# Cross-attention scores from float32r products over split keys and queries

### Which function is being tuned?

```python
def _L0_attn_ref(x, ...):            # the state scan
    A_d = jnp.exp(A[None, None] * delta[..., None])
    def step(h, inputs):
        h = Ad_t * h + Bd_t * x_t[..., None]
        y = jnp.einsum('bdn,bn->bd', h, C_t)
        return (h, y)

def _L1_xattn_ref(x, y, Wq, bq, Wk, bk, Wv, bv, W1, b1, W2, b2):
    q = (x @ Wq + bq).reshape(B, N, NUM_HEADS, HEAD_DIM)     # 8, 100, 16, 32
    k = (y @ Wk + bk).reshape(B, M, NUM_HEADS, HEAD_DIM)     # 8, 722, 16, 32
    v = (y @ Wv + bv).reshape(B, M, NUM_HEADS, HEAD_DIM)
    scale = 1.0 / np.sqrt(HEAD_DIM)
    scores = jnp.einsum('bnhd,bmhd->bhnm', q, k) * scale
    attn = jax.nn.softmax(scores, axis=-1)
    out = jnp.einsum('bhnm,bmhd->bnhd', attn, v).reshape(B, N, IMAGE_DIM)
    h = jax.nn.relu(out @ W1 + b1)
    return h @ W2 + b2

x = _layernorm(x + _L0_attn_ref(x, ...))
x = _layernorm(x + _L0_xattn_ref(x, ctx_768, ...))
x = _layernorm(x + _L0_ffn_ref(x, ...))
x = _layernorm(x + _L1_attn_ref(x, ...))
x = _layernorm(x + _L1_xattn_ref(x, ctx_768, ...))
x = _layernorm(x + _L1_ffn_ref(x, ...))
```

### What does the change do?

Keys are split into a high part, rounded to float32r by ScalarE, and a low part, the difference, taken by VectorE inside the state loop. The same is done with the queries after their projection. Both go to memory and come back arranged so that the 128 contracted rows hold two heads, with their high and low key rows; a query tile holds one head's part against both and zeros against the other head. A half of a head's scores is then the sum of two float32r products (high and low query) of 362 columns, in place of one float32 product of 361. Values and keys are computed in alternating order, with three stages each. The query copies of GpSimd are gone; the query tiles are loaded from memory, by eight transfers for a batch.

```diff
-        STG = [SQ[:, :, :].rearrange("p k t -> p (k t)")[:, D * j:D * (j + 1)] for j in range(6)]
+        VSTG, KRAW = ([SQ[:, :, :].rearrange("p k t -> p (k t)")[:, first + n * j:first + n * (j + 1)] for j in range(3)]
+                      for first, n in ((0, D), (3 * D, SH)))
+        KHI, KLO = ([at(19200 + 1086 * w + 362 * j, SH, dt=F32R) for j in range(3)] for w in range(2))
         LATE_STG = [at(6400 + D * j, D) for j in range(6)]
-        kx_dram = nc.dram_tensor("keys", [B, P, KD * S], F32).ap()
+        kz_dram = nc.dram_tensor("split_keys", [B, KD, 2, 2, DH, 2, S], F32).ap()
+        qz_dram = nc.dram_tensor("split_queries", [2, 2, DH, KD, 2, T], F32).ap()
...
+        def item(g):
+
+            b, i = g // NKV, g % NKV
+            if b == B - 1:
+                return (i, None) if i < 2 * KD else (None, i - 2 * KD)
+            if i < 2 * SJ:
+                return (None, i // 2) if i % 2 else (i // 2, None)
+            return i - SJ, None
...
-        xqw, VT = at(9600, KD, D), at(11648, KD, L)
-        KX = [at(2888 * e, KD, S) for e in range(2)]
-        QX = at(5776, KD, T)
-        QBX = [at(12664, KD, 4, L), at(9600, KD, 4, L)]
-        AO2 = at(14966, KD, T)
...
+        KZ = [at(5776 * e, KD, 2 * S, dt=F32R) for e in range(2)]
+        QZ = [at(11552 + 3200 * e, 2, 4 * KD * L, dt=F32R) for e in range(2)]
+        QXH, QXL = at(5776, KD, T, dt=F32R), at(14752, KD, T, dt=F32R)
+        QX = beside(34860, KD * T).rearrange("p (k t) -> p k t", k=KD)
+        AO2 = at(17952, KD, T)
...
-        PTX = [Rf[:, 0:4 * SJ * L].rearrange("p (j q) -> p j q", q=L), at(18166, 4 * SJ, L)]
...
+        PTX = [Rf[:, 0:4 * SJ * L].rearrange("p (j q) -> p j q", q=L), at(21152, 4 * SJ, L)]
...
+        def score_halves(i):
+
+            flat = PS[0:L, 2 * i:2 * i + 3, :].rearrange("p a s -> p (a s)")[:, 0:2 * 513]
+            return flat.rearrange("p (a s) -> p a s", a=2)[:, :, 0:SH]
...
-                b, i = g // NKV, g % NKV
+                b, (i, j) = g // NKV, item(g)
                 sp.wait_ge(kv_ev, g + 1)
-                if i < 2 * KD:
-                    first = i // 2 * S + i % 2 * SH
-                    sp.dma_start(kx_dram[b, :, first:first + SH], kv_stage(g)[:, 0:SH]).then_inc(s_kv[g % 6], 16)
+                if j is None:
+                    first, n = i % 2 * SH, key(g)
+                    for w in range(2):
+                        if w:
+                            sp.wait_ge(low_ready, n + 1)
+                        for jp in range(2):
+                            src = (KHI, KLO)[w][n % 3][2 * DH * jp:2 * DH * (jp + 1), :].bitcast(F32)
+                            sp.dma_start(kz_dram[b, i // 2, w, :, :, jp, first:first + SH].rearrange("j d s -> (j d) s"),
+                                         src).then_inc(s_kst[n % 3], 16)
                 else:
-                    j = i - 2 * KD
-                    sp.dma_start(vx_dram[b, 0:width(j), j * D:(j + 1) * D], kv_stage(g)[0:width(j), :]).then_inc(s_kv[g % 6], 16)
+                    sp.dma_start(vx_dram[b, 0:width(j), j * D:(j + 1) * D],
+                                 value_stage(g)[0:width(j), :]).then_inc(s_vst[value(g) % 3], 16)
...
+            def load_keys(b, e):
+                sp.dma_start(KZ[e].bitcast(F32), kz_dram[b, :, :, :, :, :, :].rearrange("m w j d i s -> (w j d) m (i s)")).then_inc(s_kin[e], 16)
+
+            def load_queries(b, e):
+                for j in range(2):
+                    for hl in range(2):
+                        for w in range(2):
+                            rows = slice((2 * w + j) * DH, (2 * w + j + 1) * DH)
+                            sp.dma_start(QZ[e][rows, j, 2 * KD * L * hl:2 * KD * L * (hl + 1)].bitcast(F32).rearrange("d (h q) -> d h q", q=L),
+                                         qz_dram[hl, j, :, :, :, b * L:(b + 1) * L].rearrange("d m i q -> d (m i) q")).then_inc(s_qin[e], 16)
...
+                sp.wait_ge(s_vst[j], values_stored(B * SJ, j))
+                sp.wait_ge(s_kst[j], keys_stored(B * 2 * KD, j))
+            load_keys(0, 0)
+            for e in range(2):
+                load_values(e, e)
             sp.dma_start(w1x, xw1.rearrange("(k p) o -> p k o", p=P)).then_inc(s_wm, 16)
+            for h in range(2):
+                part = slice(h * HALF, (h + 1) * HALF)
+                for hl, src, ready, before in ((0, QXH, qx_high, highs_before), (1, QXL, qx_low, lows_before)):
+                    sp.wait_ge(ready, before + (h + 1) * KD)
+                    for jp in range(2):
+                        sp.dma_start(qz_dram[hl, :, :, :, jp, part].rearrange("j d m t -> (j d) m t"),
+                                     src[2 * DH * jp:2 * DH * (jp + 1), :, part].bitcast(F32)).then_inc(s_qst, 16)
+                if h == 0:
+                    sp.wait_ge(pad_ready, 5)
+                    sp.wait_ge(s_qst, stored_before + 64)
+                    load_queries(0, 0)
+            sp.wait_ge(s_qst, stored_before + 128)
+            load_keys(1, 1)
             sp.dma_start(w2x, xw2.rearrange("(k p) o -> p k o", p=P)).then_inc(s_wm, 16)
-            for e in range(2):
-                load_kv(e, e)
+            sp.wait_ge(pad_ready, 6)
+            load_queries(1, 1)
             for b in range(2, B):
+                sp.wait_ge(x_full, (b - 1) * H1)
+                load_keys(b, b % 2)
+                load_queries(b, b % 2)
                 sp.wait_ge(otx_full, 2 * (b - 2) + 1)
-                load_kv(b, b % 2)
+                load_values(b, b % 2)
             sp.wait_ge(mx_full, 4 * KD)
...
             def scores(b, h, e):
 
                 pe.wait_ge(x_free, b * H1 + (h + 1))
+                m, j = h // 4, h % 4
                 for half in range(2):
-                    last = pe.matmul(PS[0:L, 2 * (h % 2) + half, 0:SH], QBX[e][:, h // 4, h % 4, :],
-                                     KX[e][:, h // 4, half * SH:(half + 1) * SH], start=True, stop=True)
+                    first = j // 2 * S + half * (SH - 1)
+                    for hl in range(2):
+                        head = (hl * 2 * KD + 2 * m + j // 2) * L
+                        last = pe.matmul(PS[0:L, 2 * (h % 2) + half, 0:SH + 1], QZ[e][:, j % 2, head:head + L],
+                                         KZ[e][:, m, first:first + SH + 1], start=(hl == 0), stop=(hl == 1))
                 last.then_inc(x_full, 1)
 
             def transpose_group(b, p, i):
...
 
             def kv_read(g):
 
-                b, i = g // NKV, g % NKV
+                b, (i, j) = g // NKV, item(g)
                 act.wait_ge(kv_full, g + 1)
-                if g >= 6:
-                    act.wait_ge(s_kv[g % 6], 16 * (g // 6))
-                if i < 2 * KD:
-                    act.activation(kv_stage(g)[:, 0:SH], PS[:, kv_bank(g), 0:SH], ACT.Identity,
-                                   bias=col("bk", i // 2)).then_inc(kv_ev, 1)
+                if j is None:
+                    n = key(g)
+                    if n >= 3:
+                        act.wait_ge(low_ready, n - 2)
+                        act.wait_ge(s_kst[n % 3], keys_stored(n, n % 3))
+                    act.activation(KRAW[n % 3], PS[:, kv_bank(g), 0:SH], ACT.Identity, bias=col("bk", i // 2))
+                    act.activation(KHI[n % 3], PS[:, kv_bank(g), 0:SH], ACT.Identity, bias=col("bk", i // 2)).then_inc(kv_ev, 1)
                 else:
-                    rows = width(i - 2 * KD)
-                    act.activation(kv_stage(g)[0:rows, :], PS[0:rows, kv_bank(g), :], ACT.Copy).then_inc(kv_ev, 1)
-
+                    rows, n = width(j), value(g)
+                    if n >= 3 and g < ALL_KV - LATE:
+                        act.wait_ge(s_vst[n % 3], 16 * (n // 3))
+                    act.activation(value_stage(g)[0:rows, :], PS[0:rows, kv_bank(g), :], ACT.Copy).then_inc(kv_ev, 1)
+
+            act.wait_ge(s_rows_out, 16)
             for g in range(6):
                 kv_read(g)
             act.wait_ge(sp_dve, 3 * KD + 3)
...
 
             batches3(act, attn1_scalar)
             ln_scalar(act, 3)
+            for n in range(2 * KD):
+                part = slice(n // KD * HALF, (n // KD + 1) * HALF)
+                act.wait_ge(qx_read, n + 1)
+                act.activation(QXH[:, n % KD, part], QX[:, n % KD, part], ACT.Copy).then_inc(qx_high, 1)
             act.sem_inc(x_free, 2)
             act.sem_inc(ptx_act, 1)
 
...
             for e in range(2):
                 for i in range(2):
                     pool.memset(PX[e][i][:, S:SJ * P], 0.0).then_inc(pad_ready, 1)
-            pool.memset(QBX[0], 0.0).then_inc(pad_ready, 1)
-            pool.wait_ge(qx_read, 2 * KD)
-            pool.memset(QBX[1], 0.0).then_inc(pad_ready, 1)
-            pool.wait_ge(pad_ready, 6)
-
-            def xattn_pool(b, prev, nxt, e):
-                if b is not None:
-                    if not isinstance(b, int) or b:
-                        pool.wait_ge(x_free, b * H1 - (H1 - 2))
-                    for s in range(4):
```

(145 more changed lines are left out.)

### What does the profiler show before the change?

The page is one execution under the profiler, slowest core; times in us unless marked ns, Lnnn a source line. Parts: engine busy times, 40 slices in busy tenths (PEclk is TensorE's granted clock), DMA queues, the critical chain, the costliest instruction groups (busy, mean ns, idle before and its releaser), DMA issues.

```text
span 2308.4 us, 27121 instructions
## 1 busy us (share of the span) xinstructions
PE 2060.7 (89%) x9777; PEld 1351.1 (59%) x9777; DVE 1493.0 (65%) x2013; ACT 864.5 (37%) x1362; POOL 105.1 (5%) x166
## 2 busy tenths in 40 slices
PE   5999999999998798999999988987888888969997
PEld 3555555556565697777777745845555555534443
DVE  2899998776767448999997335534555551056664
ACT  2533333211120237888886213313444442021221
POOL 0000000110101030000001100001000000000000
PEclk9999999999999799999999997589999999979998
DMA  5556653623223138999996200040211200300000
GB/s 188 190 169 174 189 171 102 241 89 122 85 93 128 40 108 313 362 360 361 361 360 255 91 0 1 0 175 1 103 52 51 96 7 1 150 0 5 10 5 11
DMA packets 89051, 301.39 MB, mean 131 GB/s; under 512 B 11352, under 2 KB 30540, under 8 KB 70412
## 3 DMA queue, kind: packets, MB, share of 16 engines
q1 hardware_dynamic: 80620, 276.48, 33.4%
q0 software_dynamic: 8352, 23.87, 3.2%
HBM read 252.50 MB, written 47.81 MB: 130 GB/s over the span
## 4 chain that ended last, share of the span: by engine, by line
PE 69%; DVE 13%; issue 10%; ACT 5%; POOL 1%; DMA 1%; SPq 0%; ACTq 0%; DVEq 0%
PE PS L963 7%; PE PS L1063 6%; PE PS L836 6%; PE PS L745 5%; PE PS L756 4%; PE PS L859 3%; PE PS L1080 3%; DVE ARENA L1584 3%; PE PS L840 3%; DVE ARENA L1568 2%; PE PS L975 2%; PE PS L1035 2%; PE PS L890 2%; PE PS L1042 2%; PE PS L935 2%
## 5 line engine op out<-in xcount | busy, mean ns | idle before, releaser
L1754 DVE TENSOR_TENSOR SPLIT<-REST,SPLIT 128x1024 fp32r<-128x1024 f32 x244 | 295.1, 1224 | 32.3 <-ACT SPLIT L1214 20.2
L1214 ACT ACTIVATE SPLIT<-REST 128x1024 fp32r<-128x1024 f32 x244 | 256.1, 1059 | 60.5 <-PE PS L863 37.4
L1947 DVE TENSOR_REDUCE ARENA<-PS 100x1 f32<-100x722 f32 x128 | 116.4, 909 | 166.0 <-PE PS L963 165.5
L963 PE MATMUL PS<-ARENA 128*100 128x361 f32 x512 | 191.1, 498 | 5.0 <-issue 4.7
L1342 ACT ACTIVATE SQ<-PS,ARENA 100x722 f32<-100x722 f32 x128 | 110.4, 863 | 211.7 <-DVE ARENA L1947 211.7
L836 PE MATMUL PS<-SPLIT 128*128 128x512 f32 x640 | 172.9, 392 | 1.5 <-issue 1.5
L1063 PE MATMUL PS<-ARENA 128*128 128x512 f32 (+1 forms) x336 | 137.0, 569 | 0.7 <-ACT ARENA L1400 0.7
L836 PEld LDWEIGHTS PS<-SPLIT 128*128 128x128 f32 x640 | 121.2, 190 | 27.0 <-issue 1.8
L745 PE MATMUL PS<-ARENA 128*100 128x361 f32 x384 | 124.3, 475 | 4.9 <-ACT ARENA L1175 4.9
L679 PE MATMUL PS<-ARENA 128*128 128x512 f32 (+1 forms) x288 | 128.5, 592 | 0.0
L674 PE MATMUL PS<-ARENA 128*128 128x361 f32 x384 | 123.2, 466 | 0.0
(11 more groups left out here) (290 smaller groups left out, 3536.6 us busy)
## 6 DMA issues: line engine op xcount, KB each, us to landing
REST<-in_wcr SPq DMA_DIRECT2D x120, 1024.0 KB, 5.5
ARENA<-bc_rows SPq DMA_DIRECT2D x32, 800.0 KB, 5.7
ARENA<-in_ctxT SPq DMA_DIRECT2D x16, 1083.0 KB, 9.9
keys<-SQ SPq DMA_DIRECT2D x64, 180.5 KB, 6.0
ARENA<-keys SPq DMA_DIRECT2D x8, 1444.0 KB
ARENA<-values SPq DMA_DIRECT2D x8, 1280.0 KB
values<-SQ SPq DMA_DIRECT2D x35, 256.0 KB, 6.2
ARENA<-in_wf POOLq DMA_DIRECT2D x33, 256.0 KB, 3.3
```

The source lines that it names most:

```text
L963: last = pe.matmul(PS[0:L, 2 * (h % 2) + half, 0:SH], QBX[e][:, h // 4, h % 4, :], KX[e][:, h // 4, half * SH:(half + 1) * SH], start=True ...
L1214: act.activation(CHW[c % 4].rearrange("p j o -> p (j o)"), CR[slot][:, c % 2 * CW:(c % 2 + 1) * CW], ACT.Copy).then_inc(ck_high, 1)
L1754: v.tensor_tensor(CLW[c % 4].rearrange("p j o -> p (j o)"), CR[slot][:, c % 2 * CW:(c % 2 + 1) * CW], CHW[c % 4].rearrange("p j o -> p (j ...
```

### How long did it take before?

| quantity | value |
|---|---|
| time, median of 3 runs | 2314.62 us (2314.41 to 2315.04) |
| time of the profiled execution | 2309.97 us |
| its span in the trace | 2308.4 us |
| PE busy (TensorE) | 2060.7 us, 89% |
| DVE busy (VectorE) | 1493.0 us, 65% |
| ACT busy (ScalarE) | 864.5 us, 37% |
| score products (L963) | 512 instructions from 1570.8 to 1920 us |
| state sums (L698) | 256 instructions from 84.4 to 382 us |

### What was predicted before the run?

VectorE was taken to bound the state loop and TensorE the last cross-attention. The sum was 2314.6 - 60 (scores) + 30 (subtractions) + 5 (store waits) + 3 (queries) = 2293 us, range 2265 to 2317.

### Faster or slower?

Run time stayed within half a per cent, up by 0.47%.

The changed kernel took 2323.83 us (median of 6 runs, 2322.11 to 2325.32) where the kernel before took 2314.71 us: a ratio of 1.0047, 95% interval 1.0034 to 1.006. It is slower by about 9 us, 0.5%.

What follows compares the result with a forecast made beforehand.

Steps and rivals of the forecast that it cites:

- the 60 us forecast: Last cross-attention: shorter score products relieve TensorE of at most 93 us, of which 60 us were to reach the end.
- the queries' way through memory: Before the first scores: storing and loading queries adds some 3 us, mostly hidden behind the second half of their projection.
- 30 us for the subtractions: State loop: VectorE, with no room, gains 64 subtractions of 361 columns at about 0.47 us each, 30 us.
- 5 us for waits on the key stores: State loop: key stages come free only when stores land, 6.0 us against a 4.7 us round; 5 us added.
- the way to a slower kernel: ScalarE stalls on key stores, holding VectorE 50 us; softmax chain leaves 50 us of gain: about 2347 us; slower 0.12.
- the price of a score product: Last cross-attention: a score instruction of 361 columns occupies 373 ns; a float32r one of 362 columns an estimated 191 ns.
- a ceiling of 93 us on the gain: Last cross-attention: 512 score instructions, each 0.18 us shorter, relieve TensorE of at most 93 us.
- two thirds of its ceiling: Last cross-attention: value products' waits and the second head's maximum queueing behind VectorE's copies leave two thirds, 60 us.
- the chain: Last cross-attention: after every second pair value products wait for maximum, exponential and copy, 35.7 us in that stretch.

### Why was the prediction wrong?

**The outcome.** The change made the kernel 9 us slower because VectorE's 64 subtractions in the state loop, where that engine had no room, cost 33.8 us (without them the changed kernel took 2290.0 us in place of 2323.8), and the shorter score products gave back only 32.5 us from first to last score product, not the 60 us forecast. The rest is small: the loop ends 4.3 us later than before even without the subtractions, and the queries' way through memory took 2.1 us. The profiled spans differ by 12.1 us, the medians by 9; 4.3 us of the former lie in unchanged layers, whose time varied from 1158 to 1166 us over the seven traces with no order by kernel.

**Right: the loop.** The forecast had 30 us for the subtractions, at 0.47 us each, and 5 us for waits on the key stores. A subtraction took 0.53 us; the last scan came 33.7 us later than before and the first mean behind the loop 38.4 us later, 34.1 us of it by the subtractions. The queries' way through memory was put at 3 us and cost 2.1 us. What the forecast gave as the way to a slower kernel, ScalarE stalled by key stores and holding up VectorE by 50 us, did not happen: ScalarE waited 64.6 us for stores, VectorE 8.8 us for ScalarE.

**Wrong: the price of a score product.** The forecast took busy time over count, 125.2 us over 336 or 373 ns, for a score instruction, scaled 270 ns for a float32r product of 512 columns to 191 ns for 362, and got a ceiling of 93 us on the gain. The 191 ns were nearly right; the 373 ns were not. Busy time over count holds the tail of the last instruction of each group of four (1.38 us busy where the next products start after 1.22 us) and the products run at the lower clock. Start to start at the full clock, in the kernel before:

```profile
1757.80 1.38 PE L963 MATMUL PS<-ARENA 128*100 128x361 f32 x4
...
1759.02 0.85 PE L975 MATMUL PS<-ident,SQ 100*128 100x100 f32 x8
```

The four instructions of a head take 1759.02 - 1757.80 = 1.22 us, 305 ns each. In the changed kernel the four of a head, from 1757.86 to the transposes at 1758.59, take 0.73 us, 183 ns each. The other heads at the full clock show the same: by the median 305 ns an instruction over 111 of them before, 184 ns over 96 after. The ceiling is 0.49 us for each of 128 heads, 63 us. Of float32 products the Trainium skill says, in FP8 and Floating Point Precision, TensorE Precision Notes, that they go through the array in four passes, and that a reduced form reads the four bytes and cuts them. The passes themselves show in no trace here; what shows is 0.61 us for a half of 361 columns in float32, as two instructions, against 0.37 us for two float32r products of 362.

**Wrong: two thirds of it at the same clock.** The forecast took two thirds of its ceiling as what reaches the end, a share that it did not work out, and had no term for the clock. As it stood the change gave 32.5 us, half of the 63. Two thirds of 63 us would be 42 us, and that is about what the change gave when the long wait of TensorE was dealt with on both sides: 44.4 us with the idle time filled by useless products (342.5 to 298.1 us), 43.9 us with the copy that the value products wait for moved ahead (310.7 to 266.8 us). That the guessed share fits there may be luck. The other 12 us went to the clock. Between 1571 and 1920 us of the kernel before the granted clock was 0.96, in the changed kernel's stretch 0.88; with six useless products in each 1.7 us wait of the changed kernel it was 0.95, and the stretch was 18.6 us shorter for 192 more products. In some turns the clock fell from 2.4 to 1.2 GHz at the end of such a wait, and the same 48 value products took 2.23 us in place of 1.24. The Trainium skill, TensorE: Matmul & The Clock Gate, HAM oscillation — how this bites in real kernels, describes a related swing: a loop whose products are shorter than the wait for a transfer between them, so that every turn starts at the low clock. The trace agrees only in part: here too the low clock begins at the end of a wait, but the waits of 1.7 us were a fifth of a turn of 8.6 us, and some turns started low and others did not.

**Half seen: the chain.** That the value products wait behind maximum, exponential and copy was in the forecast, as the reason for taking two thirds. Moving one copy shortened the stretch by 49.9 us in the changed kernel and by 38.5 us in the one before. TensorE's idle time there fell by nearly the same in both, 28.9 us (72.1 to 43.3) and 28.6 us (60.7 to 32.1); the rest is busy time, 21.2 us and 9.9 us less, as the clock rose from 0.88 to 0.96 and from 0.96 to 0.99. So the wait was the largest single loss of the stretch, it was in both kernels, and it cost the changed kernel some 11 us more by way of the clock.

What lies between 44 us and the ceiling of 63 us can be put down too. With the copy moved on both sides TensorE's busy time is 55.2 us lower in the changed kernel (278.61 to 223.45) and its idle time 11.2 us higher (32.1 to 43.3), which leaves 43.9. The idle time is in part the scores waiting for exponentials, 10.0 us against 0.3. The 8 us that the busy time lacks to 63 fit a clock of 0.96 in place of 0.99, worth at most 266.8 x 0.03, some 8 us, by estimate; no run tests that part alone.

**Left open.** In the query and key projections of the self-attention, which the change does not touch, the clock was 0.94 in the changed kernel (1353 to 1409 us) and 1.00 before (1313 to 1366 us). The layers around them vary as much from trace to trace, so this is no sign of the change; what sets it was not tried.

### What carries over to other kernels?

Price a product by start to start inside a group at the full clock, not by busy time over count, and then ask what the engine will do with the time it is given: if it waits, the clock can take part of the gain back, here 12 of 44 us. Work put into the gaps of a loop costs its full time if the engine that does it is the one without gaps: 64 subtractions cost 33.8 us. Before shortening the products ahead of a wait, look at the order of the engine that ends it: moving one copy of ScalarE took the changed kernel from 2323.8 to 2279.0 us and the one before from 2314.7 to 2279.6 us.

### What was not expected of the hardware?

Useless work made a stretch faster: 192 more products (384 instructions), 26 us more busy time of TensorE (243.86 to 269.41 us), and 18.6 us less time, since the granted clock went from 0.88 to 0.95. And ScalarE's 64.6 us of waiting for stores, with a longest wait of 11.3 us, hardly reached the loop: VectorE waited 8.8 us for ScalarE in all.
